# Loads and stores in smaller pieces over several heads, and a weight's remainder in two halves

**Profiler page.** How to read it: one execution, slowest core, us unless ns; L and a number is a source line. 1 busy time by engine, 2 the same in 40 slices (tenths; PEclk the granted TensorE clock), 3 DMA queues, 4 the chain that set the end, 5 groups by cost and what they waited for, 6 DMA issues and landing times.

```text
span 1558.4 us, 25672 instructions
## 1 busy us (share of the span) xinstructions
PE 1526.5 (98%) x8368; PEld 1328.7 (85%) x8368; DVE 1317.3 (85%) x2820; ACT 1130.2 (73%) x2516; POOL 962.2 (62%) x1208
## 2 busy tenths in 40 slices
PE   7999999999999999999999999999999999999997
PEld 6878888888888888888888888888888877888885
DVE  6888888888888888888888888888888878788888
ACT  5777787777777877787777777777777875555553
POOL 2667666766676667666766676667566754454444
PEclk9999999999999999999999999999999999999999
DMA  8455555556554645464546554655566541111100
GB/s 288 86 87 89 85 119 89 89 89 119 96 98 88 118 88 89 89 116 88 89 89 121 90 103 82 122 89 88 99 119 128 103 126 41 42 41 51 45 15 27
DMA packets 458629, 144.81 MB, mean 93 GB/s; under 512 B 435456, under 2 KB 449792, under 8 KB 458496
## 3 DMA queue, kind: packets, MB, share of 16 engines
q1 hardware_dynamic: 458496, 143.18, 47.7%
HBM read 25.70 MB, written 8.39 MB: 22 GB/s over the span
## 4 chain that ended last, share of the span: by engine, by line
PE 49%; DVE 23%; ACT 15%; issue 7%; DMA 3%; POOL 1%; SPq 0%; DVEq 0%; ACTq 0%
PE ring L791 24%; PE ring L865 8%; PE ring L1442 7%; ACT probs L512 6%; PE out_ps L879 5%; DVE probs L700 5%; DVE pT_lo L687 4%; PE out_ps L1466 3%; ACT half_hi L476 3%; DVE kT_lo L673 3%; ACT kT_hi L458 2%; ACT zT_hi L458 2%; DVE v_lo L673 2%; DVE probs L706 1%; DMA turned_hi<-half_hi 1%
## 5 line engine op out<-in xcount | busy, mean ns | idle before, releaser
L421 POOL TENSOR_TENSOR half_lo<-probs,half_hi 128x512 f16<-128x512 f32 (+3 forms) x512 | 507.7, 1022 | 18.4 <-DMA turned_lo<-half_lo 15.7
L415 POOL TENSOR_SCALAR probs<-probs,row_inv 128x512 f32<-128x512 f32 (+3 forms) x512 | 265.0, 537 | 405.7 <-DVE row_inv L709 405.7
L512 ACT ACTIVATE probs<-probs,neg_max 128x512 f32<-128x512 f32 (+3 forms) x512 | 284.6, 556 | 271.4 <-DVE neg_max L706 270.7
L706 DVE CUSTOM_DVE_ANT_0 probs<-probs,key_rel 128x512 f32<-128x512 f32 (+3 forms) x512 | 264.8, 536 | 56.6 <-DVE probs L700 2.0
L700 DVE TENSOR_SCALAR probs<-ring 128x512 f32<-128x512 f32 (+1 forms) x384 | 227.4, 592 | 2.9 <-POOL half_lo L421 2.3
L476 ACT CAST half_hi<-probs 128x512 f16<-128x512 f32 (+3 forms) x512 | 207.8, 458 | 3.5 <-DMA turned_hi<-half_hi 2.8
L482 ACT ACTIVATE pT_hi<-turned_hi 128x1664 fp32r<-128x1664 f16 x128 | 204.4, 1597 | 0.0
L1070 POOL TENSOR_TENSOR kept_lo<-hid,kept_hi 128x512 fp32r<-128x512 f32 x62 | 103.4, 1694 | 141.8 <-ACT kept_hi L1134 141.8
L687 DVE TENSOR_SCALAR pT_lo<-turned_lo 128x1664 fp32r<-128x1664 f16 x128 | 177.3, 1385 | 1.2 <-DMA turned_lo<-half_lo 1.0
L791 PE MATMUL ring<-kT_hi,qT_hi 128*128 128x512 f32 (+3 forms) x512 | 168.7, 330 | 5.6 <-DVE kT_lo L673 5.5
L791 PE MATMUL ring<-kT_lo,qT_hi 128*128 128x512 f32 (+3 forms) x512 | 166.1, 324 | 0.0
(11 more groups left out here) (167 smaller groups left out, 4055.6 us busy)
## 6 DMA issues: line engine op xcount, KB each, us to landing
xin<-x SPq DMA_DIRECT2D x8, 512.0 KB, 4.8
attn_T<-out_T SPq DMA_DIRECT2D x7, 512.0 KB, 3.9
x<-x SPq DMA_DIRECT2D x7, 512.0 KB, 4.0
attn_in<-attn_T SPq DMA_DIRECT2D x7, 512.0 KB, 4.9
out<-y_out SPq DMA_DIRECT2D x7, 512.0 KB, 3.0
wq_raw<-wqT SPq DMA_DIRECT2D x4, 512.0 KB, 9.8
wk_raw<-wkT SPq DMA_DIRECT2D x4, 512.0 KB, 10.4
wv_raw<-wvT SPq DMA_DIRECT2D x4, 512.0 KB, 10.9
```

Source lines behind the costliest of these rows:

```text
L415: pool.tensor_scalar(blk, blk, row_inv[:, n:n + 1], PROB_SCALE, ALU.mult, ALU.mult).then_inc(probs_ready, 1)
L421: pool.tensor_tensor(half[1][:, cols], probs[:, AREA[i]:AREA[i] + WIDTH[i]], half[0][:, cols], ALU.subtract).then_inc(half_lo_ready, 1)
L512: act.activation(blk, blk, ACT.Exp, bias=neg_max[:, i:i + 1], scale=-1.0, accum_out=row_sum[:, n:n + 1]).then_inc(exp_done, 1)
L706: dve.tensor_tensor_reduce(blk, blk, key_rel[:, S - WIDTH[i]:S], -SLOPE[h], 3e38, ALU.add, ALU.min, neg_max[:, i:i + 1]).then_inc(max_read ...
```

**Timings so far.**

- time, median of 3 runs: 1561.58 us (1559.27 to 1561.69)
- the profiled execution's own time: 1560.33 us
- its span: 1558.4 us
- TensorE matmul busy: 1526.5 us (98%)
- VectorE busy: 1317.3 us (85%)
- ScalarE busy: 1130.2 us (73%)
- GpSimd busy: 962.2 us (62%)
- DMA, mean over the span: 93 GB/s, queue busy 47.7% of 16 engines
- rows in: loads of 512 KB: 8, median 4.8 us to landing
- outputs out of attention: stores of 512 KB: 7, median 3.9 us to landing

**Task.**

```python
h = _layernorm(x, axis=-1) * (1 + ca) + sa
x = x + ga * _L0_attn_ref(h, Wq, Wk, Wv, Wo)     # causal, with a linear bias by key
h = _layernorm(x, axis=-1) * (1 + cb) + sb
x = x + gb * _L0_ffn_ref(h, w_gate, w_up, w_down)  # silu(gate) * up, the 2 largest of each 4 kept
```

**Change tried.** The next batch's rows are loaded by four DMAs of 128 rows, one each in slots 2 to 5, with a semaphore for each tile. The attention output is stored in two halves, in slots 6 and 7. In the last batch both halves of the store and the first two tiles are issued in slot 2, the other two tiles and the reload of the first attention output in slot 3. From slot 1 on, a weight chunk's remainder is made by two instructions of half the size, one before the remainder of v and one after it; the seven chunks that are split before slot 1 are made by two instructions too, one right after the other.

```diff
         def store_attention(b, src):
-            sp.wait_ge(out_taken, KT * (b + 2))
-            sp.dma_start(attn_T[b].rearrange("(k p) n -> p k n", p=P), src[:, :, :]).then_inc(out_T_free, 16)
-
-        def load_x(b):
+            for k in range(KT):
+                store_half(b, src, k)
+
+        def store_half(b, src, k):
+            sp.wait_ge(out_taken, KT * (b + 1) + k + 1)
+            sp.dma_start(attn_T[b, k * P:(k + 1) * P, :], src[:, k, :]).then_inc(out_T_free, 16)
+
+        def load_x(b, tiles):
             sp.wait_ge(hT_ready, KT * b)
-            sp.dma_start(xin[:, :, :], x[b % B].rearrange("(t p) d -> p t d", p=P)).then_inc(x_loaded, 16)
+            for t in tiles:
+                sp.dma_start(xin[:, t, :], x[b % B, t * P:(t + 1) * P, :]).then_inc(x_tile_loaded[t], 16)
 
         for g in range(HEADS):
             b, h = divmod(g, H)
-            if h == BEHIND:
-                if b > 0:
-                    store_attention(b - 1, out_T)
-                load_x(b + 1)
-                if b == LAST:
-                    sp.wait_ge(out_T_free, 16 * B)
-                    sp.dma_start(h_full[:, :, :], attn_T[0].rearrange("(k p) n -> p k n", p=P)).then_inc(attn_loaded, 16)
+            if b < LAST:
+                if BEHIND <= h < BEHIND + TT:
+                    load_x(b + 1, [h - BEHIND])
+                if b > 0 and STORE_FROM <= h < STORE_FROM + KT:
+                    store_half(b - 1, out_T, h - STORE_FROM)
+            elif h == BEHIND:
+                store_attention(b - 1, out_T)
+                load_x(b + 1, [0, 1])
+            elif h == BEHIND + 1:
+                load_x(b + 1, [2, 3])
+                sp.wait_ge(out_T_free, stored_through(LAST))
+                sp.dma_start(h_full[:, :, :], attn_T[0].rearrange("(k p) n -> p k n", p=P)).then_inc(attn_loaded, 16)
...
-        def weight_lo(n):
+        def weight_lo(n, halves=range(2)):
             dve.wait_ge(weights_hi, n + 1)
-            dve.tensor_tensor(weight_chunk(n, 1), chunk_of(raw, n), weight_chunk(n, 0).bitcast(F32),
-                              ALU.subtract).then_inc(weights_lo, 1)
+            dst, whole, first = weight_chunk(n, 1), chunk_of(raw, n), weight_chunk(n, 0).bitcast(F32)
+            size = dst.shape[1] // 2
+            for a in halves:
+                part = slice(a * size, (a + 1) * size)
+                dve.tensor_tensor(dst[:, part, :], whole[:, part, :], first[:, part, :], ALU.subtract).then_inc(weights_lo, 1)
...
+            if g > 0:
+                for n in LO_IN_SLOT.get(g, ()):
+                    weight_lo(n, [0])
             if ahead:
                 lo(("v", g + 1), [v_part(s, g + 1) for s in range(2)])
...
             for n in LO_IN_SLOT.get(g, ()):
-                weight_lo(n)
+                weight_lo(n, [1] if g > 0 else range(2))
...
-                pe.wait_ge(weights_lo, CHUNK[w, g // 4] + 1)
+                pe.wait_ge(weights_lo, 2 * CHUNK[w, g // 4] + 2)
```

More of the change, by code:

```diff
@@ L89, with stored_through @@
 GATE_UP_HI_IN_SLOT = {HEADS - 6: 0, HEADS - 4: 1, HEADS - 3: 2}
+STORE_FROM = 6
+def stored_through(batches):
+    return 16 + 16 * KT * batches
 def slot_uses(g):
@@ L240, in attention_phase @@
     x_loaded = sem("x_loaded")
+    x_tile_loaded = [sem(f"x_tile_loaded{t}") for t in range(TT)]
     stats_steps = sem("stats_steps")
@@ L490, in take_out @@
             act.wait_ge(out_summed, b + 1)
-            act.wait_ge(out_T_free, 16 * b + 16)
+            act.wait_ge(out_T_free, stored_through(b))
             act.wait_ge(gate_picked, b + 1)
@@ L573, in vector_heads @@
         dve.tensor_tensor(c_silu[:, :, :], c_sb[:, :, :], c_exp[:, :, :], ALU.mult).then_inc(c_ready, 1)
-        def weight_lo(n):
+        def weight_lo(n, halves=range(2)):
             dve.wait_ge(weights_hi, n + 1)
-            dve.tensor_tensor(weight_chunk(n, 1), chunk_of(raw, n), weight_chunk(n, 0).bitcast(F32),
-                              ALU.subtract).then_inc(weights_lo, 1)
+            dst, whole, first = weight_chunk(n, 1), chunk_of(raw, n), weight_chunk(n, 0).bitcast(F32)
[3 more added lines that the diff above has]
+                dve.tensor_tensor(dst[:, part, :], whole[:, part, :], first[:, part, :], ALU.subtract).then_inc(weights_lo, 1)
         def statistics(count, tiles=range(TT), src=xin):
-            if tiles[0] == 0:
-                dve.wait_ge(x_loaded, 16 * count)
             for t in tiles:
+                dve.wait_ge(x_tile_loaded[t], 16 * (count - 1))
                 dve.bn_stats(bn[:, t, :], src[:, t, :]).then_inc(stats_steps, 1)
@@ L646, in first_residual @@
         def first_residual():
-            dve.wait_ge(x_loaded, 16 * (B + 1))
+            for t in range(TT):
+                dve.wait_ge(x_tile_loaded[t], 16 * B)
             for n in range(KT):
@@ L714, in slot @@
             if h == H - 2:
-                dve.wait_ge(out_T_free, 16 * b + 16)
+                dve.wait_ge(out_T_free, stored_through(b))
                 modulate("ln", b + 1, b + 2)
@@ L1042, in sync_mlp @@
             if b == LAST:
-                sp.wait_ge(out_T_free, 16 * (B + 1))
+                sp.wait_ge(out_T_free, stored_through(B))
             load(b)
```

**Forecast.** TensorE's matmuls were taken to run almost without a gap through the attention heads, VectorE close behind at 85% busy. Sum: 1561.6 + 0 (weight remainders) - 1 (transfers) = 1560.6 us, 8 in 10 between 1556 and 1564.5.

**Outcome.** Run time went up by 0.66%.

| | before | after |
|---|---|---|
| time, median of 5 runs | 1561.58 us (1559.27 to 1562.66) | 1572.0 us (1567.94 to 1574.85) |
| ratio, 95% interval | | 1.0066 [1.0048, 1.0085] |
| span of the profiled execution | 1558.4 us | 1566.1 us |
| VectorE busy | 1317.3 us | 1326.4 us |

The kernel became slower by 0.66%, about 10 us. The profiled execution of after is the fastest of its five, so its trace holds 7.7 us of that. First the page of after: busy time of each engine, and the DMA issues of the two changed transfers with their size and median time to landing.

The account below looks back on a forecast made before the run.

Parts of the forecast that it names:

- the weight's remainder in two halves: First batch, VectorE: two halves cost about 1.20 us against 1.26 us whole; -1 to +1 us over nine heads.
- 0.60 us for 512 elements: First batch, VectorE: v_lo's time from start to start, taken as the price of each half of the weight's remainder.
- The order itself gives 0: First batch: halves on both sides of v_lo leave the work per head unchanged, and v_lo 0.6 us later delays nothing; 0.
- That VectorE paces these slots: First batch: VectorE shows no idle time behind pT_lo, so its added or saved time counts in full, -1 to +1 us.
- The transfers: Later batches: smaller loads and stores spread the collision; a gain of 1 us, a fifth of at most 4.8 us.
- the slot of 10.07 us: Later batches: a head after the two transfers, against 9.27 us during them; the 0.80 us was taken as partly theirs.
- the way named for a slower end at 1569 us: Small transfers ahead of transposes cost 0.2 us in six heads of seven batches, 8 us; slower by over 0.2%: 0.14.

**Why the prediction was wrong.**

The prediction was 1560.6 us (1556 to 1564.5), about no change, with -1 to +1 us for the weight's remainder in two halves and a gain of 1 us for the smaller transfers. Measured were 1572.0 us against 1561.58 us.

**The main cause.** VectorE's subtraction with both inputs in SBUF can't proceed while GpSimd is in a subtraction that reads SBUF, and the change starts it twice in each of nine slots, the first time 0.6 us earlier in VectorE's order, when GpSimd still has 0.83 us of a piece to do. In these nine slots of the first batch the weight's remainder mostly costs 1.41 + 0.95 us where the whole mostly cost 1.34 us; in the trace the nine slots grew from 94.88 to 102.12 us. With the halves alone, and the old transfers, the kernel is slower by a ratio of 1.0059 [1.0047, 1.0071]; with the new transfers alone it stays, 1.0007 [0.9998, 1.0015]. With the halves where they are and the old transfers, but with GpSimd writing zeros instead of subtracting, each half took 0.67 us and the nine slots 91.62 us instead of 102.00 us.

The Trainium skill, "SBUF — State Buffer", section "Who interferes with whom", states that a VectorE instruction with two SBUF inputs contends with a GpSimd instruction that reads SBUF, and not with one that only writes. The traces agree on the first: 1.41 and 0.95 us against a reading GpSimd. On the second they agree in the one overlap there is: a fill of 256 columns (0.31 us) ran inside a half of 0.67 us, and neither was longer than without the other (0.31 and 0.68 us); the other half had no fill beside it.

**The step that failed: "0.60 us for 512 elements".** The price of a half was taken from v_lo, which has the same shape and operation, and 0.60 us from start to start. But v_lo reads one input from PSUM, and the weight's remainder reads both from SBUF. The two halves were put at 1.20 us together and take 2.22 us (1.34 us from 77.64 to 78.98, 0.88 us from 79.58 to 80.46), against 1.26 us for the whole: 0.96 us more. Slots 3 to 9 grew by 0.93 us each, which makes 8.4 us in nine, where the prediction had -1 to +1 us. The price without the wait was right: 0.59 to 0.60 us from start to start where GpSimd didn't subtract. The prediction used no row of GpSimd.

**"The order itself gives 0" was wrong too.** The prediction held that moving one half ahead of v_lo changes nothing. The work from one head's k_lo to the next one's was the same, but its place against GpSimd's wasn't. With one whole remainder, merely moved ahead of v_lo, that instruction took 1.94 us for 1.34, the nine slots 5.4 us longer than with the transfers alone, and the ratio was 1.0030 [1.0019, 1.0041]. With both halves left behind v_lo they took 0.81 and 0.92 us, the nine slots 2.7 us longer, and the ratio was 1.0035 [1.0025, 1.0044]. So in the nine slots the earlier start is the larger part, and the second start, between whose two halves a GpSimd piece gets in, adds to it. The times of these two kernels don't differ (1563.75 and 1563.85 us), as halves also cost outside the nine slots (see the sum below).

**That VectorE paces these slots** the prediction took for granted, when it counted VectorE's time one for one, and it held: VectorE's work grew by 0.96 us, single slots went from 10.23 to 11.15 us and from 10.53 to 11.46 us, and TensorE waited 6.7 us for the attention output's remainder, where it hadn't waited for it at all.

**The transfers** were put at a gain of 1 us. With them alone the kernel took 1560.31 us beside 1559.31 us, ratio 1.0007 [0.9998, 1.0015]; a gain above 0.3 us lies outside that. The loads' landing went from 4.8 to 2.9 us, and no engine had waited for it in later batches. The step that failed here was to read the slot of 10.07 us behind the two large transfers as partly theirs. In four other kernels with the same large transfers that slot took 9.28 to 9.71 us, and with the small ones 9.50 and 9.63 us: one row of one batch was no sample. That small transfers ahead of the transposes slow every slot, the way named for a slower end at 1569 us, didn't happen either; that 1569 us lies near the measured time is chance. (The heads fill eight batches, and not seven as the prediction begins; no term hangs on it.)

**What the parts add up to.** Three parts were found. The nine slots are 8.4 us longer than with the transfers alone (7.2 us longer than before, whose slots 1 and 2 happened to be 1.1 us longer in the trace). In slot 0 ahead of them, two chunks in back-to-back halves last 1.58 and 1.76 us against 1.27 and 1.45 us, and five more 1.28 against 1.22 us: up to 0.9 us. In the feed-forward part TensorE waited 1.6 us more for normalized rows, 1.2 us of it behind the two places where a small GpSimd instruction (rstd) took 2.63 us instead of 1.02 us. Together that is 10.9 us, against 10.3 us by the ratio (0.0066 x 1561.58), whose interval of 7.5 to 13.3 us holds it. With the halves alone it is 8.2 + 0.9 + 0.9 = 10.0 us, of 7.3 to 11.1 us measured; with both halves behind v_lo 2.7 + 0.9 + 0.9 = 4.5 us, of 3.9 to 6.9 us. The long rstd stands in every trace with halves (four) and in none without (three). Why halves in the first batch bring it about over 1,200 us later is open; a shift of GpSimd against VectorE there is possible and was not tested.

**What to carry to other kernels.**

Before an instruction of VectorE is split or moved, look where its inputs lie and what GpSimd does at that time: with both inputs in SBUF its price here was its work plus the rest of GpSimd's piece, and that wait showed as a longer duration and not as idle time. Two subtractions of one shape, one with an input in PSUM and one with both in SBUF, had different prices here (0.68 us against 0.81 to 1.41 us). One long instruction, issued just before GpSimd changes from one piece to the next, was the best of the four orders tried; each further start is one more chance to arrive behind a GpSimd piece. Where traces are compared, compare them to the end of the span: here 1.6 us of the loss stood in the feed-forward part, over 1,200 us behind the changed instructions.

**What the runs showed of the hardware.**

- For these subtractions the wait takes turns, piece by piece. A VectorE subtraction that arrived during a GpSimd piece of 384 columns began its work when that piece was done, and GpSimd's next piece then waited: 128 columns took 0.42 us in a later batch, but 0.87, 0.88 and 1.41 us behind 512 or 1,024 elements of VectorE.
- 0.58 us of work, taken from the first half of after (1.41 - 0.83 us), explains three other durations of a half: 0.22 + 0.58 = 0.80 us (0.81 measured), 0.33 + 0.58 = 0.91 us (0.92) and 0.41 + 0.58 = 0.99 us (0.95).
- pT_lo, a scaling with one SBUF input, took 1.35 us in most heads and 1.11 us when GpSimd only wrote, and then it was GpSimd that lost: its fill of 128 columns took 1.08 us beside pT_lo, and the larger one of 512 columns 0.53 us. In slot 1 it was the other way round: the fill took 0.20 us and pT_lo 1.61 us. The same section of the Trainium skill's "SBUF — State Buffer" states that such a scaling can run in a mode that uses both ports and contends with GpSimd. The long fill agrees with that; no run here took pT_lo apart.
